# Two graph layers: some chunks of rows fetched one row at a time by the queues of SyncE and ScalarE

## The edit

In layer one the last chunk of every 32 is skipped by GpSimd: 97 chunks. SyncE fetches 64 of its rows and ScalarE the other 64, each with its own small DMA whose source row comes from a register. For that, the loops over pairs are unrolled 32 times instead of 16, and pieces are padded to whole turns of 32 pairs, so that a piece of 512 chunks runs 640 pairs instead of 624. In layer two SyncE fetches the first two chunks of every tile but the first: 48 chunks, 256 row DMAs a tile. TensorE's waits are changed to match. The diff, cut to its core; ScalarE's `fetch_aside` and `tell_aside` are the same with rows 64 to 127 and semaphores of their own, and its copies for the sorting are put between the fetches in the same order by pairs.

```diff
-        RING0, U0, LAG0, BUF0, HALF, WIDE = 192, 16, 2, 4, 312, 512
+        RING0, U0, LAG0, BUF0, HALF, WIDE = 192, 32, 2, 4, 320, 512
+        REGS = 16
...
-            return 16 * len(range(m, c, LANES))
+            return 16 * sum(1 for x in range(m, c, LANES) if not aside(x))
+
+        def aside(c):
+
+            return c % U0 == U0 - 1
...
+
+        def order_of(others):
+
+            items = [(max(consumed(c - RING0) if c >= RING0 else 0, sorted_at(k)) + 24, 1, n)
+                     for n, (k, c) in enumerate(ASIDE)]
+            return [(kind, what) for key, kind, what in sorted(items + others)]
...
             slot_tab = sb("slot_tab", [1, 2, GMAX], I32, ph)
-            block_tab = sb("block_tab", [1, 2, LAG0 + GMAX], I32, ph)
+            block_tab = sb("block_tab", [1, 2, cdiv(LAG0 + GMAX, REGS) * REGS], I32, ph)
+            aside_idx = sb("aside_idx", [1, 2, HALVED], I32, ph)
...
+                    def fetch_aside(n):
+                        k, c = ASIDE[n]
+                        j, q = c - PIECES[k][0], quads(k)
+                        at = j % q * P + j // q
+                        if n and ASIDE[n - 1][0] != k:
+                            tell_aside(n - 1)
+                        sp.wait_ge(s_gidx, k + 1)
+                        sp.dma_start(aside_idx[0:1, 0, :], gidx[0:HALVED, k % 2, at:at + 1]).then_inc(s_aidx[0], 16)
+                        if n and ASIDE[n - 1][0] == k:
+                            tell_aside(n - 1)
+                        sp.wait_ge(s_aidx[0], 16 * (n + 1))
+                        if c >= RING0:
+                            sp.wait_ge(s_mm0, consumed(c - RING0))
+                        for r in range(0, HALVED, REGS):
+                            nodes = nc.values_load_multi_w_load_instructions(
+                                aside_idx[0:1, 0, r:r + REGS], engines=[mybir.EngineType.SP], min_val=0,
+                                max_val=N - 1,
+                                skip_runtime_bounds_check_because="they are numbers of nodes")[1]
+                            for u in range(REGS):
+                                p = r + u
+                                sp.dma_start(ring[p:p + 1, c % RING0, :], yt[bass.ds(nodes[u], 1), :]
+                                              ).then_inc(s_arow[4 * 0 + n % 4], 16)
+
+                    def tell_aside(n):
+                        landed, count = rows_landed(0, n)
+                        sp.wait_ge(landed, count)
+                        sp.nop(nofuse=True).then_inc(s_aside[0], 1)
+
+                    loads = [(IBASE[k - 2] + U0 * CUTS[k - 2][1] if k >= 2 else 0, 0, k) for k in range(1, len(PIECES))]
+                    sp.wait_ge(s_yout[0], 16 * cdiv(STEPS, 2))
+                    sp.wait_ge(s_yout[1], 16 * (STEPS // 2))
+                    for rows, n in order_of(loads):
+                        if rows:
+                            fetch_aside(n)
+                        else:
+                            sp.wait_ge(s_sort, SORTED[n - 1]["keys"])
+                            piece(n)
+                    tell_aside(len(ASIDE) - 1)
 
...
-                            after(pool, s_get[c % LANES], 16 * (c // LANES))
+                            if aside(c):
+                                continue
+                            after(pool, s_get[c % LANES], landed0(c % LANES, c))
...
-                        blocks = load(k, U0 * i, n)
                         for u in range(n):
+                            if u % REGS == 0:
+                                blocks = load(k, U0 * i + u, min(REGS, n - u))
                             g = IBASE[k] + U0 * i + u
                             match(k, g, u, U0 * i + u)
                             if not head or u >= LAG0:
-                                add(g - LAG0, u - LAG0, blocks[u])
+                                add(g - LAG0, u - LAG0, blocks[u % REGS])
                             if k == LASTP and isinstance(i, int) and U0 * i + u - LAG0 >= READY:
                                 settle(U0 * i + u - LAG0 - READY)
 
...
                             c = c0 + u
-                            pe.wait_ge(s_get[c % LANES], 16 * (U0 // LANES) * i + 16 * (c // LANES + 1))
+                            if aside(c):
+                                for m in range(2):
+                                    pe.wait_ge(s_aside[m], i + (c // U0 + 1))
+                            else:
+                                each = sum(1 for x in range(c % LANES, U0, LANES) if not aside(x))
+                                pe.wait_ge(s_get[c % LANES], 16 * each * i + landed0(c % LANES, c + 1))
                         after(pe, s_acc0, g + 1 - BUF0)
...
 
+        SIDE = 2
+
+        def by_pool(c):
+
+            return c - SIDE * sum(1 for a in START[1:] if a < c)
+
         def landed(m, t):
 
-            return 16 * len(range(m, START[t] + ROWS[t], LANES))
+            return 16 * len(range(m, by_pool(START[t] + ROWS[t]), LANES))
 
...
+
+                    def beside(t, k):
+                        c = START[t] + k
+                        sp.dma_start(side_idx[0:1, :], src[c * P:(c + 1) * P].rearrange("(o l) -> o l", o=1)).then_inc(s_sidx, 16)
+                        sp.wait_ge(s_sidx, 16 * ((t - 1) * SIDE + k + 1))
+                        for r in range(0, P, U1):
+                            nodes = nc.values_load_multi_w_load_instructions(
+                                side_idx[0:1, r:r + U1], engines=[mybir.EngineType.SP], min_val=0, max_val=N - 1,
+                                skip_runtime_bounds_check_because="they are numbers of nodes")[1]
+                            for u in range(U1):
+                                sp.dma_start(ring[r + u:r + u + 1, SLOT[t] + k, :], hx[bass.ds(nodes[u], 1), :]
+                                             ).then_inc(s_side[2 * k + t % 2], 16)
...
                             sources(t + 1)
+                        if 1 <= t < TILES:
+                            sp.wait_ge(s_mm, max(1, START[t] + SIDE - 1 - RING + NB))
+                            for k in range(SIDE):
+                                beside(t, k)
                     sp.wait_ge(s_srct, TILES)
...
-                        for r in range(rows_of(t)):
+                        for r in range(SIDE if t else 0, rows_of(t)):
                             c = START[t] + r
+                            nth = by_pool(c)
...
                         pe.wait_ge(s_prep, PREP * (t + 1))
                         for m in range(LANES):
                             pe.wait_ge(s_gath[m], landed(m, t))
+                        if t:
+                            for k in range(SIDE):
+                                pe.wait_ge(s_side[2 * k + t % 2], 16 * P * ((t + 1) // 2))
                         pe.transpose(ps_s[0:n, 0, :], ring[:, SLOT[t]:SLOT[t] + n, D + 1], ident[:, :]).then_inc(s_as, 1)
```

More of the change, by code:

```diff
@@ L216, in build @@
             cuts[0] = 1
-        assert N < 1 << NODE_BITS and all(c % LANES == 0 for c, n, level in PIECES)
+        assert N < 1 << NODE_BITS and all(c % U0 == 0 for c, n, level in PIECES) and RING0 % U0 == 0
         def spread(level, no):
@@ L253, in consumed, with aside_below, sorted_at @@
             return IBASE[k] + (INC[k] if c == c0 + cols - 1 else c - c0 + NB)
+        ASIDE = [(k, c) for k, (c0, cols, level) in enumerate(PIECES) for c in range(c0, c0 + cols) if aside(c)]
+        HALVED = P // 2
+        def aside_below(k):
+            return sum(1 for x, c in ASIDE if x < k)
+        def sorted_at(k):
+            return IBASE[k - 1] + U0 * CUTS[k - 1][PARTS] if k > 1 else 0
+        def order_of(others):
+            items = [(max(consumed(c - RING0) if c >= RING0 else 0, sorted_at(k)) + 24, 1, n)
+                     for n, (k, c) in enumerate(ASIDE)]
+            return [(kind, what) for key, kind, what in sorted(items + others)]
         s_kin = sem("s_kin")
@@ L292, in build @@
         s_spot = sems("s_spot_", LANES)
+        s_aidx = sems("s_aidx_", 2)
+        s_arow = sems("s_arow_", 8)
+        s_aside = sems("s_aside_", 2)
         with ExitStack() as ph:
@@ L420, in build, with rows_landed @@
             CLEARS = cdiv((E + NP) * 2 // P, 13 * D)
+            def rows_landed(e, n):
+                return s_arow[4 * e + n % 4], 16 * HALVED * (n // 4 + 1)
             with nc.Block() as block:
@@ L475, in _ @@
                             store(j)
-                    for k in range(1, len(PIECES)):
-                        sp.wait_ge(s_sort, SORTED[k - 1]["keys"])
-                        piece(k)
+                    def fetch_aside(n):
[20 more added lines that the diff above has]
+                                              ).then_inc(s_arow[4 * 0 + n % 4], 16)
@@ L600, in _, with fetch_aside @@
                             scale(j)
-                    for k in range(1, len(PIECES)):
-                        for n in range(TURNS):
-                            turned(k, n)
+                    def fetch_aside(n):
```

(61 more changed lines are left out.)

## What the kernel has to compute

```python
# layer one (row = src, col = dst, with self loops)
norm = deg_inv_sqrt[row] * deg_inv_sqrt[col]
out = segment_sum(norm[:, None] * (x @ W + b)[col], row, num_segments=N)
x = layernorm(x + out)
# layer two (with self loops)
h = x @ W
e = leaky_relu((h @ att_src)[src] + (h @ att_dst)[dst], 0.2)
e = exp(e - segment_max(e, dst)[dst])
alpha = e / (segment_sum(e, dst)[dst] + 1e-16)
out = segment_sum(h[src] * alpha[:, None], dst, num_segments=N) + bias
x = layernorm(x + out)
```

## Baseline

| | us |
|---|---|
| median of three executions | 8435.96 (8432.37 to 8449.81) |
| the profiled execution | 8433.42 |
| its span | 8431.6 |
| GpSimd busy | 6260.1 (74%) |
| VectorE busy | 5152.4 (61%) |
| TensorE busy | 4640.2 (55%) |
| ScalarE busy | 1206.5 (14%) |
| DMA engines busy, mean of 16 | about 25% |

### Its profile

The page is one execution under the profiler, slowest core; times in us unless marked ns, Lnnn a source line. Parts: engine busy times, 40 slices in busy tenths (PEclk is TensorE's granted clock), DMA queues, the critical chain, the costliest instruction groups (busy, mean ns, idle before and its releaser), DMA issues. The chain is left out here.

```text
span 8431.6 us, 115288 instructions
## 1 busy us (share of the span) xinstructions
PE 4640.2 (55%) x15968; PEld 3496.7 (41%) x15969; DVE 5152.4 (61%) x18818; ACT 1206.5 (14%) x3996; POOL 6260.1 (74%) x6560
## 2 busy tenths in 40 slices
PE   3564656745655655676625645645645654654655
PEld 3343444434444444453404434434433433443444
DVE  7767678577587577563625545645645654654668
ACT  2000000000000000000403113113212212212314
POOL 6777777777777777777677777777777777777774
PEclk7576766666666666665655555555555555555555
DMA  4222222222222222222422222222222222222232
GB/s 140 52 55 52 52 55 53 53 54 53 53 55 52 53 52 52 52 53 52 109 52 55 55 56 55 55 56 55 55 56 55 55 56 55 55 56 55 55 69 71
DMA packets 329360, 491.74 MB, mean 58 GB/s; under 512 B 113405, under 2 KB 225358, under 8 KB 328762
## 3 DMA queue, kind: packets, MB, share of 16 engines
q0 software_dynamic: 206336, 419.71, 21.4%
q1 hardware_dynamic: 109768, 62.24, 2.7%
q10 hardware_dynamic: 12914, 6.40, 0.3%
HBM read 456.73 MB, written 31.19 MB: 58 GB/s over the span
## 5 line engine op out<-in xcount | busy, mean ns | idle before, releaser
L546 POOL DMA_INDIRECT ring<-yt,gidx x3125 | 2991.9, 957 | 966.3 <-issue 442.2
L1539 POOL DMA_INDIRECT ring<-hx,gidx x3125 | 2958.3, 947 | 955.2 <-issue 741.2
L1171 PE MATMUL ps_bank<-ring,oh 128*128 x7788 | 2166.2, 421 | 1357.3 <-DVE oh L901 849.3
L1171 PEld LDWEIGHTS ps_bank<-ring,oh 128*128 128x128 f32 x7788 | 1645.1, 271 | 1879.7 <-issue 1813.5
L1723 PE MATMUL ps_a<-ring,oh 128*128 x6444 | 1990.2, 486 | 364.6 <-DVE oh L1976 201.7
L1723 PEld LDWEIGHTS ps_a<-ring,oh 128*128 128x128 f32 x6444 | 1582.4, 306 | 772.5 <-issue 606.4
L901 DVE TENSOR_SCALAR oh<-iota_row,dloc 128x128 f32<-128x128 f32 x3894 | 1162.8, 299 | 615.5 <-issue 544.8
L908 DVE TENSOR_TENSOR y<-y,ps_bank 128x128 f32 x3894 | 1116.9, 287 | 591.9 <-PE ps_bank L1171 499.1
L1983 DVE SCALAR_TENSOR_TENSOR acc<-acc,fade,ps_a 128x130 f32 x3152 | 1102.2, 350 | 155.8 <-PE ps_a L1723 30.0
L1976 DVE TENSOR_SCALAR oh<-iota_row,dloc 128x128 f32<-128x128 f32 x3222 | 998.1, 310 | 271.7 <-PE ps_a L1723 224.6
L1598 ACT ACTIVATE ring<-ring,wcol 128x129 f32<-128x129 f32 x3125 | 918.3, 388 | 0.8
(11 more groups left out here) (287 smaller groups left out, 2179.1 us busy)
## 6 DMA issues: line engine op xcount, KB each, us to landing
ring<-yt,gidx POOLq DMA_INDIRECT x3125
ring<-hx,gidx POOLq DMA_INDIRECT x3125
hx<-ring SPq DMA_DIRECT2D x25, 260.0 KB
ring<-hx SPq DMA_DIRECT2D x25, 260.0 KB
yt<-y SPq DMA_DIRECT2D x25, 256.0 KB, 2.9
x_dram<-ring SPq DMA_DIRECT2D x25, 256.0 KB, 2.3
ring<-x_dram SPq DMA_DIRECT2D x25, 256.0 KB, 5.7
xs<-in_x SPq DMA_DIRECT2D x24, 256.0 KB, 4.4
```

The costliest lines, as they stand in the source:

```text
L546: pool.indirect_dma_start(ring[:, c % RING0, :], None, yt, bass.IndirectOffsetOnAxis(gidx[:, k % 2, at:at + 1], 0)).then_inc(s_get[c % LAN ...
L1171: pe.matmul(ps_a[u % BUF0][:, :], oh[:, u % BUF0, :], ring[:, bass.ds(slot, 1), :].rearrange("p o f -> p (o f)"), start=True, stop=True).t ...
L1539: pool.indirect_dma_start(ring[:, (c + OFF) % RING, :], None, hx, bass.IndirectOffsetOnAxis(gidx[:, t % 2, r:r + 1], 0)).then_inc(s_gath[c ...
```

## Expected

GpSimd issuing gathers, 1.25 us a chunk, was taken to bound both layers. Taking away 121 + 60 = 181 us gives 8433 - 181 = 8252; some 15 us may be lost to VectorE. Predicted 8270 us, range 8235 to 8520.

## Timing with the edit

Change in run time: -1.7%.

The changed kernel takes 8292.1 us (median of four executions, 8290.55 to 8292.79). Its ratio to the kernel before is 0.9826, with a 95% interval of 0.9809 to 0.9843. That is 144 us less. The span of its profiled execution is 8289.9 us.

What follows compares the result with a forecast made beforehand.

Steps and rivals of the forecast that it cites:

- forecast of 181 us: GpSimd's gathers in both layers: 97 chunks fewer save 121 us, 48 fewer save 60, all on the path if SyncE and ScalarE keep up.
- a row at 0.42 us: SyncE's and ScalarE's queues: a row DMA with register load and address takes 0.42 us, against 0.60 allowed before overhead.
- the 1.32 us: TensorE: sixteen register loads with the loop's end cost about 1.32 us, 0.08 us each.
- half a chunk in layer one: Each of two queues in layer one: 64 rows take 27 us plus some 5 for fetching numbers and waiting, within 39.
- 113 us of a period of 157: SyncE in layer two: 256 rows a tile take 108 us plus some 5, within 157 us.
- The rival that ends slower: Row DMAs on the queues: 0.70 us a row with its load, ending near 9900 us; slower by over 0.2% had chance 0.32.
- the loss in layer one: VectorE's one-hots in layer one: 640 pairs instead of 624 a piece, 0.6 us a pair, may lose some 15 us of gain.

## Afterwards

### Why the prediction was right, and which term of it missed

The change takes 97 chunks of layer one and 48 of layer two from GpSimd, and the kernel became 144 us faster: 8292.1 us against a forecast of 8270.

**The main cause is that GpSimd makes fewer gathers, and it bounds both layers.** A gather costs it 0.95 us and a gap of 0.30 us, 1.25 us in all, before and after. With the change of layer two alone the kernel took 8375.9 us, 61 us less for 48 gathers less. With everything but the 97 chunks of layer one it took 8368.8 us; adding them brought the other 77 us. The forecast of 181 us as the full worth of 145 chunks was right in size: with ScalarE's first two fetches moved ahead of its copies the kernel took 8248.2 us, 189 us under the kernel before.

**SyncE and ScalarE keep up.** The forecast added up a row at 0.42 us, from 0.24 for a small DMA, 0.08 for a register load and 0.1 for the address, and found room for it; it measured 0.486 us on SyncE in layer two and 0.477 in layer one. Only this whole was measured: no run shows what the load or the address takes by itself, and the 1.32 us from which the forecast took the load is put down in the trace to waits for ScalarE and VectorE. For half a chunk in layer one it forecast 32 us and 33.6 were measured, of 38.8 allowed. In layer two it forecast 113 us of a period of 157, and 131 were measured, to which the tile's other transfers and their wait add 8; 19.6 us were left. The rival that ends slower (a row at 0.70 us, the queue sets the period, 9900 us) was a mechanism of this kernel, only beyond its edge: with three chunks a tile on SyncE the tile took 197.5 us and the kernel 9332.1.

**The step that failed is the loss in layer one.** The forecast took some 15 us off the gain for VectorE, because a piece of 512 chunks now runs 640 pairs instead of 624. It gave no working for the 15 us: by its own 0.6 us a pair the 96 pairs more are 58 us of VectorE's work, and VectorE had the time for them. With the padding and the loops of 32 pairs but no chunk aside in layer one, GpSimd had no gap above 0.9 us, and the kernel was not slower than with layer two's change alone (8368.8 and 8375.9 us).

The loss that came was of another kind and three times as large. ScalarE's program has the five copies for the sort of the second piece ahead of its first fetch. It idled 103 us for the first of them, began to fetch at 298.6 us, and delivered a half every 33 us to a TensorE that makes 32 pairs in 21 us where nothing holds it up (301.0 to 322.4 us with the two fetches put ahead). TensorE waited 47.8 us in four pieces, and at chunk 320, one turn of the ring later, GpSimd waited 43.6 us for a slot. With two fetches put ahead of the copies, GpSimd's wait vanished and 43.9 us came back. The padding is in that wait too, though not through VectorE's work: the slot comes free 16 pairs later, by estimate 10 of the 43.6 us, and with ScalarE in time it costs 0.2 us.

The forecast had compared rates only. A queue of 33 us against a period of 39 does keep up, but not from the start if it starts 132 us late. The kernel before had 16 us to spare at chunk 320, and the changed one had none: the ten chunks skipped bring GpSimd there 12.5 us earlier.

That 8292 came so near 8270 is partly luck: the term that was taken off stood for a loss that did not occur, and covered a third of one that the forecast did not see.

### What to carry to other kernels

Here work moved from the engine that bounds a loop to idle queues paid its price on that engine, 1.25 us a chunk, as long as each helper's time for a turn stayed below the period: 138 us of 158. At 197.5 us of work it lost 40 us a tile. Compare not only rates but starts: look for what stands ahead of the helper's first item in its own program, because ScalarE here stood 103 us before a copy while the rows it could have fetched were ready. A gap in the bounding engine may be caused one turn of the ring earlier, so follow the slot back to who used it, and to what that one waited for. And an engine that is given less work comes round the ring sooner, which uses up the room that others had.

### What the runs showed of the hardware

A DMA of one row with its address in a register took SyncE 0.486 us (520 B, layer two) and 0.477 us (512 B, layer one) in all with the register's load, twice the 0.22 to 0.25 us of the smallest DMAs with a fixed address. ScalarE took 0.46 us (29.51 / 64). ScalarE's fetches did not slow SyncE's: while ScalarE still fetched nothing, SyncE's 64 rows took as long as the 30.25 and 30.55 us they took about 2000 us, where both were fetching. What ScalarE takes with SyncE at rest was not seen.

```profile
170.60 30.32 SPq L526 DMA_DIRECT2D ring<-yt  x64
```

A row DMA is two packets. The pages of the kernel before, of the changed one, and of the one with the change of layer two alone, the queues of SyncE (q1) and ScalarE (q10) (packets, MB, share of 16 engines):

```profile
q1 hardware_dynamic: 109768, 62.24, 2.7%
q10 hardware_dynamic: 12914, 6.40, 0.3%
```

```profile
q1 hardware_dynamic: 142328, 68.72, 3.2%
q10 hardware_dynamic: 33090, 9.64, 0.5%
```

```profile
q1 hardware_dynamic: 122152, 65.48, 2.9%
```

The change of layer two alone adds 12384 packets to q1 for 6144 rows and 48 fetches of numbers: 2 each. What each packet carries is read out of these counts; the profile doesn't mark it. 18560 row DMAs raised the two queues' shares from 3.0% to 3.7% only.

VectorE stood idle longer in the loops of 16 pairs than in those of 32. In the kernel before, VectorE's one-hots wait 544.8 us in 204 gaps of up to 4.3 us in which it waits for nothing that the profile shows; in the changed kernel it is 95.2 us in 106 gaps of up to 1.6 us, though the registers are still loaded 16 at a time. The waits of the two kernels:

```profile
DVE oh L901 <- issue: 544.8, 204, 4.3
```

```profile
DVE oh L1008 <- issue: 95.2, 106, 1.6
```

Where those gaps come from wasn't tried. They were worth next to nothing here, since GpSimd bounds the layer: the loops of 32 with the padding took 7 us less in all.
